# Group-wise first block and a reordered last block in a spectral mixing kernel

**Profile.** One profiled execution on the slowest core, in us unless ns is written; L12 is line 12 of the kernel. 1 busy time (PEld: TensorE's weight loads), 2 busy tenths in 40 slices (PEclk: granted clock), 3 DMA queues, 4 the chain that ended last, 5 costly groups with the idle time before them and its releaser, 6 DMA issues.

```text
span 481.4 us, 9808 instructions; the slowest of 8 cores (478.9 to 481.4 us)
## 1 busy us (share of the span) xinstructions
PE 446.9 (93%) x3992; PEld 364.6 (76%) x3992; DVE 292.9 (61%) x594; ACT 190.7 (40%) x368; POOL 93.3 (19%) x93
## 2 busy tenths in 40 slices
PE   2758999999999999999987899999999999999996
PEld 2758877688775897768753578888888888888885
DVE  0222356833578455683697578777777777777762
ACT  1222668635786557853794321122122112212210
POOL 2000000100001000000020244443443344344340
PEclk9899999999999999999998999999999999999999
DMA  7999148896458946787304479978888888885113
GB/s 202 328 338 340 62 152 274 261 277 232 147 206 252 280 191 181 259 285 261 85 6 176 117 209 304 293 236 244 243 257 261 251 253 232 234 229 201 72 58 133
DMA packets 49563, 103.76 MB, mean 216 GB/s; under 512 B 3056, under 2 KB 35824, under 8 KB 41584
## 3 DMA queue, kind: packets, MB, share of 16 engines
q1 hardware_dynamic: 49072, 102.08, 67.3%
q0 software_dynamic: 448, 1.06, 0.9%
HBM read 69.58 MB, written 33.55 MB: 214 GB/s over the span
## 4 chain that ended last, share of the span: by engine, by line
PE 80%; DVE 7%; DMA 6%; ACT 3%; issue 3%; SPq 1%; POOL 1%; DVEq 0%; POOLq 0%
PE ps L380 12%; PE ps L382 12%; PE ps L381 12%; PE ps L430 11%; PE ps L405 9%; PE ps L416 6%; PE ps L464 6%; PE ps L418 6%; PE ps L374 6%; DMA xbuf<-xw 6%; DVE E_lo L617 2%; PE ps L438 1%; ACT shrunk L534 1%; DVE V L632 1%; ACT E_hi L552 1%
## 5 line engine op out<-in xcount | busy, mean ns | idle before, releaser
L380 PE MATMUL ps<-u_hi,fuse_hi 128*128 128x512 f32 x256 | 100.8, 394 | 1.3 <-POOL u_lo L699 0.8
L382 PE MATMUL ps<-u_hi,fuse_lo 128*128 128x512 f32 x256 | 100.7, 393 | 0.0
L381 PE MATMUL ps<-u_lo,fuse_hi 128*128 128x512 f32 x256 | 100.7, 393 | 0.0
L405 PE MATMUL ps<-cst,xbuf 128*64 128x66 f32 x2048 | 71.9, 231 | 20.2 <-DMA xbuf<-xw 15.8
L405 PEld LDWEIGHTS ps<-cst,xbuf 128*64 128x64 f32 x2048 | 67.1, 144 | 29.2 <-issue 21.8
L699 POOL TENSOR_TENSOR u_lo<-fuse_raw,u_hi 128x512 fp32r<-128x512 f32 x32 | 41.8, 1306 | 106.0 <-ACT u_hi L499 93.7
L382 PEld LDWEIGHTS ps<-u_hi,fuse_lo 128*128 128x128 f32 x256 | 48.2, 188 | 10.7
L380 PEld LDWEIGHTS ps<-u_hi,fuse_hi 128*128 128x128 f32 x256 | 48.2, 188 | 10.4 <-issue 1.4
L381 PEld LDWEIGHTS ps<-u_lo,fuse_hi 128*128 128x128 f32 x256 | 48.2, 188 | 8.4
L699 POOL TENSOR_TENSOR u_lo<-modes,u_hi 128x512 fp32r<-128x512 f32 x32 | 41.3, 1290 | 67.2 <-ACT u_hi L499 52.9
L499 ACT ACTIVATE u_hi<-modes 128x512 fp32r<-128x512 f32 x32 | 20.2, 632 | 85.8 <-DVE modes L594 85.8
(11 more groups left out here) (49 smaller groups left out, 521.7 us busy)
## 6 DMA issues: line engine op xcount, KB each, us to landing
xbuf<-xw SPq DMA_DIRECT2D x31, 1024.0 KB, 9.5
et<-spill SPq DMA_DIRECT2D x64, 256.0 KB, 4.3
xbuf<-xp SPq DMA_DIRECT2D x16, 1024.0 KB, 9.0
out<-ot_even SPq DMA_DIRECT2D x8, 1024.0 KB, 6.8
spill<-E_hi SPq DMA_DIRECT2D x14, 512.0 KB, 6.6
spill<-E_lo SPq DMA_DIRECT2D x14, 512.0 KB, 6.8
out<-modes SPq DMA_DIRECT2D x7, 1024.0 KB, 7.1
xbuf<-xw SPq DMA_DIRECT2D x2, 512.0 KB, 8.0
```

What stands on the lines that cost most here:

```text
L380: mm(mix_out(o), w_hi, u_hi[m % 2][:, k, :], start=(k == 0), stop=False)
L381: mm(mix_out(o), w_hi, u_lo[m % 2][:, k, :], start=False, stop=False)
L382: return mm(mix_out(o), w_lo, u_hi[m % 2][:, k, :], start=False, stop=(k == CB - 1))
L405: last = mm(bank(n, i // 4)[h0:h0 + H // 2, (i % 4) * SN:(i % 4 + 1) * SN], xc[:, q % XB, c0 + i, h0:h0 + H // 2], f_w, start=True, stop=True)
```

**Old kernel.**

| | before |
|---|---|
| time, median of 3 runs | 500.84 us (484.29, 500.84, 501.25) |
| profiled execution, its own time | 483.18 us |
| its span, slowest core | 481.4 us |
| spans of the 8 cores | 478.9 to 481.4 us |
| PE busy | 446.9 us (93%) |
| DVE busy | 292.9 us (61%) |
| ACT busy | 190.7 us (40%) |
| POOL busy | 93.3 us (19%) |
| PE waited for DMA of xw, whole span | 15.8 us in 8 waits, longest 8.6 us |
| PE waited for the copies into V (`i1`), whole span | 5.2 us in 5 waits, longest 3.1 us |

**Computes.**

```python
Z = jnp.fft.rfft2(x, axes=(-2, -1), norm='ortho')            # x: 4 x 512 x 128 x 128, float32
Zr = jnp.transpose(Z.real.reshape(b, NB, BS, Hf, Wf), (0, 3, 4, 1, 2))   # NB = 8 groups of BS = 64 channels
Zi = jnp.transpose(Z.imag.reshape(b, NB, BS, Hf, Wf), (0, 3, 4, 1, 2))
hr, hi = _complex_linear(Zr, Zi, w1_real, w1_imag, b1_real, b1_imag)     # one 64 x 64 matrix per group
hr = jax.nn.gelu(hr, approximate=False)
hi = jax.nn.gelu(hi, approximate=False)
yr, yi = _complex_linear(hr, hi, w2_real, w2_imag, b2_real, b2_imag)
yr = _softshrink(yr, LAM)
yi = _softshrink(yi, LAM)
...
# the first 64 x 33 modes take yr, yi, the others keep Z
y = jnp.fft.irfft2(Zr_out + 1j * Zi_out, s=(h, w), axes=(-2, -1), norm='ortho')
y = jnp.einsum('oc,bchw->bohw', fuse_w, y)
return x + y
```

**Change tried.** In the first block the two groups of 64 channels are worked on one after the other: once the first 8 `s1` jobs are done, `s2`, `l1` and `l2` of the first group stand between the second group's `s1` jobs. An `s2` job then holds 16 modes of one group, and `l1` and `l2` jobs take two stretches of one group rather than one of both. Bw of the first block is laid out by group. In the last block the first tile's three `i2` jobs stand before `s2` 1, 2 and 3; the `mix` jobs are cut in two each (`mix` and `mix_next`) and spread, one of them ahead of `t` 4; one more `i2` (second tile, last block's channels) stands in the job list, which now holds all four of that tile's. The copies of one `i1` job are moved behind those of `t` 3.

```diff
-I2_BEFORE = (("l1", 2), ("l2", 2), ("l2", 3))
+FIRST_ORDER = (("s1", 8), ("s2", 0), ("s1", 2), ("s2", 1), ("s1", 2), ("l1", 0), ("s2", 2), ("l1", 1), ("l2", 0), ("s1", 2),
+               ("l1", 2), ("l2", 1), ("l2", 2), ("s1", 2), ("t", 0), ("next", 2), ("s2", 3), ("s2", 4), ("next", 2), ("l1", 3), ("s2", 5),
+               ("next", 2), ("l1", 4), ("l2", 3), ("next", 2), ("l1", 5), ("l2", 4), ("next", 2), ("l2", 5), ("t", 1), ("next", 2))
+I2_BEFORE = (("s2", 1), ("s2", 2), ("s2", 3))
...
-AHEAD = [(0, k) for k in range(FIRST)] + [(1, 0), (1, 1), (0, CB - 1), (1, 2)]
+L_PAIRS = 3
+
+
+def mlp_parts(cb, j):
+
+    return [(j // L_PAIRS, 2 * (j % L_PAIRS) + i) if cb == 0 else (i, j) for i in range(2)]
+
+
+def mlp_input(cb, j):
+
+    return j if cb == 0 else ((j + 1) * LN - 1) // KH // 8
+
+
+def results(cb, j):
+
+    if cb == 0:
+        return L_PAIRS * (j % 2) + j // 2 + 2 if j < T_JOBS - 1 else L_JOBS
+    return -(-min(16 * (j // 2 + 1), KW) * KH // LN)
+
+
+def s2_count(cb, j):
+
+    return cb * S2_JOBS + (cb > 0) + j + 1
+
+
+
+AHEAD = [(0, k) for k in range(FIRST)] + [(1, 0), (1, 1), (0, CB - 1), (1, 2), (1, CB - 1)]
...
-        for stage, j in MLP_ORDER:
+        for stage, j in FIRST_ORDER if cb == 0 else MLP_ORDER:
+            if cb == 0:
+                if stage == "s1":
+                    jobs += [job for _, job in zip(range(j), first_s1)]
+                elif stage == "next":
+                    jobs += some_s1(j)
+                else:
+                    jobs.append((stage, j, cb))
+                continue
...
-            jobs += [("i1", 0, cb), ("i1", 1, cb), ("t", 2, cb), ("t", 3, cb), ("t", 4, cb), ("i1", 2, cb)] + last_rows_back(cb)
-            jobs += [("mix", 0, cb)] + [("i2", j, cb) for j in range(FIRST, len(AHEAD))] + [("mix", 1, cb)]
+            jobs += [("i1", 0, cb), ("i1", 1, cb), ("t", 2, cb), ("t", 3, cb), ("mix", 0, cb), ("t", 4, cb), ("i1", 2, cb), ("i1", 3, cb)]
+            jobs += [("mix_next", 0, cb), ("i0", 0, cb), ("i2", FIRST, cb), ("i2", FIRST + 1, cb), ("mix", 1, cb), ("i2", FIRST + 2, cb)]
+            jobs += [("mix_next", 1, cb)] + [("i2", j, cb) for j in range(FIRST + 3, len(AHEAD))]
...
+        if stage == "mix_next":
+            slot_of.append(None)
+            before.append(None)
+            continue
...
+        if (stage, j, cb) == ("t", 3, CB - 1):
+            free = [free[0], free[2], free[3], free[1]]
...
+COPIES = list(JOBS)
+COPIES.remove(("i1", 1, CB - 1))
+COPIES.insert(COPIES.index(("t", 3, CB - 1)) + 1, ("i1", 1, CB - 1))
...
+        Bw_first = Bw[:, 0, :, :].rearrange("p m c -> p (m c)").rearrange("p (g m c) -> p g m c", g=2, c=BS)
+
+        def bw_out(cb, c0):
...
-                    wait_for(taken("s1", S1_JOBS - 1, cb))
+                    wait_for(taken("s1", S1_JOBS // 2 - 1 if cb == 0 and j < 3 else S1_JOBS - 1, cb))
...
+                    g, a = j // 3, j % 3
+                    if cb == 0 and a == 2:
+                        for r in range(2):
+                            last = mm(bank(n, r)[0:BS, 0:KH], Bw_first[:, g, KN, :], f_hr[:, r * KH:(r + 1) * KH], start=True, stop=True)
+                    else:
+                        for i in range(8 if cb == 0 else min(8, KW - 8 * j)):
...
-                    if (j, cb) == (2, CB - 1):
-                        raise_u(0, FIRST - 1)
-
-            for n, job in enumerate(JOBS):
-                if job == ("s1", S1_JOBS - 1, 0):
+
+            for job in COPIES:
...
+                if job == ("l1", 2, CB - 1):
+                    raise_u(0, FIRST - 1)
```

More of the change, by code:

```diff
@@ L72, in forward_jobs @@
     last = CB - 1
-    jobs = [("s1", j, 0) for j in range(S1_JOBS)]
+    jobs = []
+    first_s1 = iter([("s1", j, 0) for j in range(S1_JOBS)])
     def last_rows_back(cb):
@@ L106, in slots @@
     free, slot_of, before, user = [0, 1, 2, 3], [], [], {}
-    for n, (stage, _, _) in enumerate(JOBS):
+    for n, (stage, j, cb) in enumerate(JOBS):
+        if stage == "mix_next":
+            slot_of.append(None)
+            before.append(None)
+            continue
         slot = free.pop(0)
@@ L187, in spectral_mix, with pair @@
         ps = ctx.enter_context(nc.psum_tensor("ps", [P, 8, 512], fp32))
+        Bw_first = Bw[:, 0, :, :].rearrange("p m c -> p (m c)").rearrange("p (g m c) -> p g m c", g=2, c=BS)
+        def bw_out(cb, c0):
+            if cb == 0:
+                return Bw_first[:, c0 // BS, :, c0 % BS:c0 % BS + 4]
+            return Bw[:, cb % 2, :, c0:c0 + 4]
+        def pair(g, m):
+            return Bw_first[:, g, m:m + 2, :].rearrange("p m c -> p (m c)")
         def bank(n, half):
@@ L329, in _ @@
             for m in range(ETB, TILES):
[L331 to L334, removed]
+                last_read = TURN[m - ETB, CB - 1]
+                if last_read < len(AHEAD):
+                    sp.wait_ge(job_done, DONE["i2", last_read, CB - 1])
+                else:
+                    sp.wait_ge(i2_done, last_read + 1 - len(AHEAD))
                 for k in range(CB):
@@ L354, in taken @@
                 counts = {"s1": {"b_act": n, "b_dve": n}, "s2": {"z_act": n, "z_dve": n}, "l1": {"h_act": n}, "l2": {"y_act": n},
-                          "t": {"v_act": min(n, T_JOBS - 1), "v_dve": n}, "i0": {"e0_act": n}, "i1": {"e_dve": n}, "i2": {"u_ready": n}, "mix": {}}[stage]
+                          "t": {"v_act": min(n, T_JOBS - 1), "v_dve": n}, "i0": {"e0_act": n}, "i1": {"e_dve": n}, "i2": {"u_ready": n}, "mix": {}, "mix_next": {}}[stage]
+                if stage == "s2":
+                    return {"z_act": s2_count(cb, j), "z_dve": s2_count(cb, j)}
                 return {name: cb * PER[name] + v for name, v in counts.items()}
@@ L372, in inverse_w @@
                     pe.wait_ge(u_ready, turn - 1)
+                elif turn >= len(AHEAD):
+                    user = max(n for n in range(len(JOBS)) if SLOT[n] == I2_SLOTS[turn - len(AHEAD)])
+                    for name, v in taken(*JOBS[user]).items():
+                        pe.wait_ge(evac[name], v)
                 for h in range(TH):
@@ new lines, in forward_job @@
+                    if cb == 0 and a == 2:
+                        for r in range(2):
+                            last = mm(bank(n, r)[0:BS, 0:KH], Bw_first[:, g, KN, :], f_hr[:, r * KH:(r + 1) * KH], start=True, stop=True)
+                    else:
+                        for i in range(8 if cb == 0 else min(8, KW - 8 * j)):
+                            kw = 16 * a + 2 * i if cb == 0 else 8 * j + i
+                            o = bank(n, i // 4)[:, (i % 4) * P:(i % 4 + 1) * P]
+                            real_only = kw == KN
+                            re = pair(g, kw) if cb == 0 else Bw[:, cb % 2, kw, :]
+                            last = mm(o, re, f_hr, start=True, stop=real_only)
+                            if not real_only:
+                                im = pair(g, KW + kw) if cb == 0 else Bw[:, cb % 2, KW + kw, :]
+                                last = mm(o, im, f_hi, start=False, stop=True)
@@ L419, in forward_job @@
                 elif stage in ("l1", "l2"):
+                    parts = mlp_parts(cb, j)
                     if stage == "l1":
-                        layer, src = 0, modes[:, :, j * LN:(j + 1) * LN]
-                        wait_for(taken("s2", ((j + 1) * LN - 1) // KH // 8, cb))
+                        layer, src = 0, [modes[:, g, chunk * LN:(chunk + 1) * LN] for g, chunk in parts]
+                        wait_for(taken("s2", mlp_input(cb, j), cb))
                     else:
-                        layer, src = 2, hid[:, j % 2, :, :]
+                        layer, src = 2, [hid[:, j % 2, i, :] for i in range(2)]
@@ L429, in forward_job @@
                     for i in range(2):
-                        last = mm(bank(n, i)[:, 0:LN], mlp_w[:, cb % 2, layer + i, :], src[:, i, :], start=True, stop=True)
+                        last = mm(bank(n, i)[:, 0:LN], mlp_w[:, cb % 2, layer + parts[i][0], :], src[i], start=True, stop=True)
                 elif stage == "t":
                     wait_for({})
-                    if j % 2 == 0:
-                        pe.wait_ge(d_ready, cb * L_JOBS - (-min(16 * (j // 2 + 1), KW) * KH // LN))
+                    if j % 2 == 0 or cb == 0:
+                        pe.wait_ge(d_ready, cb * L_JOBS + results(cb, j))
                     cols = [(j % 2, 16 * (j // 2) + 2 * i) for i in range(8)] if j < T_JOBS - 1 else [(0, KW - 2), (1, KW - 2)]
@@ L447, in forward_job @@
                     last = inverse_w(*PIECES[j])
+                elif stage == "mix_next":
+                    for k in range(FIRST):
+                        last = mix(0, 2 * j + 1, k)
                 elif stage == "mix":
@@ L455, in forward_job @@
                         parts_ready(0, k)
-                    for o in (2 * j, 2 * j + 1):
-                        for k in range(FIRST):
-                            last = mix(0, o, k)
+                    for k in range(FIRST):
```

(54 more changed lines are left out.)

**Forecast.** TensorE, busy 93% of the span, was taken to bound the kernel, so only its idle time could be had. 5 + 1 + 6 - 1 = 11 us off 484.3 us gives 473 us, range 466 to 489 us.

**Outcome.** New time over old: 0.9846, so faster.

| | before | after |
|---|---|---|
| times | 484.29, 500.62, 500.84, 501.25 us | 476.25, 477.52, 477.99, 492.99 us |
| median | 500.73 us | 477.75 us |
| ratio after / before | | 0.9846, interval 0.9816 to 0.9876 |
| profiled execution, its own time | 483.18 us | 477.99 us |
| span, slowest core | 481.4 us | 476.2 us |

The kernel became 1.5% faster, about 7.5 us of 484. The two medians can't be divided by each other: the times around 500 and 493 us are executions in which the cores of one die got a lower clock, and the ratio leaves them out.

A forecast was written before the change was run, and what follows sets the result against it.

The forecast's parts named there:

- more than 2% faster: Whole kernel: the outcome given chance 0.63, against 0.34 for within 2% and 0.03 for slower by over 2%.
- I count 5.0 us: First block, from the fifth chunk on: s2, l1, l2 of the first group fill TensorE's waits for x, 5.0 us.
- up to 2 us of smaller gaps: First block, between the listed rows: smaller TensorE gaps may add up to 2 us; 1 us entered the sum.
- the added matmul time: Whole kernel: the change was said to add no matmul work worth counting.
- Forming the first tile's u earlier relieves VectorE, and a mix job fills the wait: Last block, i1's waits for copies into V: 4.4 us of waiting and 3.0 of slow clock, 6 us counted.
- its busy share: Last block: VectorE busy 9.39 of 10 us in the stretch where i1 waits for its copies into V.
- The 3.0 us for the slow clock: Last block, after the long wait: clock granted 0.66, eight matmuls take 6.66 us instead of 3.67.
- 1 us lost: Third early piece asks sooner for rows the block before has just spilled; 1 us lost.
- The wait of 1.60 us for spilled rows: Last block: this wait depends on a round trip through DRAM; none of it counted as gain.

The follow-up runs named there:

- the early pieces alone: Against the kernel before, only the first tile's three i2 jobs and their copies moved forward in the last block; ratio 1.0008 (0.9996 to 1.0021).
- the tail alone: Against the kernel before, last block's mix jobs cut and spread, one more piece, the three i2 jobs left in place; 478.67 us beside 483.12.

**Why the prediction was right in direction and too large.**

The forecast was 473 us, 11 us less than the lowest time before; the kernel took 477.75 us, by the ratio 7.5 us less. Faster was right, and the time lies in the range of 466 to 489 us, a wide one. But more than 2% faster had a chance of 0.63, and it was 1.5%.

**The main cause of the outcome.** The tail of the last block carries the larger part. There TensorE waited 3.10 us for VectorE's copies of a transpose, and on the slowest core its clock then fell, so that eight matmuls took 6.66 us. With one mix job put into that wait and one copy of VectorE put behind the copies of V, the wait is gone and the matmuls take 3.74 us. Over the eight cores the stretch from i1 job 2 of the third block to the end fell from 268.2 to 263.7 us. The last block's change alone made the kernel 5.2 us faster (ratio 0.9892), the first block's alone 3.6 us (0.9926); these two are uncertain by 1.4 us each.

**"I count 5.0 us" in the first block, and up to 2 us of smaller gaps: the step that failed.** The forecast took TensorE's gaps behind the fourth chunk of x for their worth, 5.0 us and 1 us for smaller ones, 6 us in all. Over the eight cores the stretch that holds them became 3.2 us shorter. The gaps themselves are all gone. On core 2, the slowest, they sum to 7.1 us before (1.20 + 2.02 + 0.26 + 0.91 + 1.78 + 0.97; the last two are not ended by a load, as the forecast had it for the 1.78, but by nothing that the profile shows), and the changed kernel waits for no load after its fourth chunk; from its first s2 to i1 job 2 it needs the same 67.0 us on all eight cores, where the old first block varies by 1.7 us from core to core. But the work put into the gaps brought costs of its own, and the forecast had no term for them; it put the added matmul time at nothing:

| core 2, end of the fourth chunk to i1 job 2 | before | after |
|---|---|---|
| length | 70.7 us | 67.6 us |
| TensorE idle | 8.2 us | 3.7 us |
| of that, waits that only one of them has | 7.1 us | 2.6 us |
| rest (length less idle) | 62.5 us | 63.9 us |

New waits take 0.57 + 0.49 + 0.53 + 1.02 = 2.6 us, and the same matmuls are busy 1.4 us longer: the s2 stage has 0.9 us of small matmuls for its last mode where it had two of the large ones, and there are more changes from one kind of job to another, as the timelines show; no run parts the two. 7.1 - 2.6 - 1.4 leaves 3.1 us. The other cores agree: over all eight the same stretch, from the end of the fourth chunk on, fell from 70.7 to 67.6 us. With both early transposes moved past their neighbouring jobs the new waits summed to 3.7 us, and with a pair of other jobs moved ahead of the second transpose to 2.5 us, while the stretch from the first s2 to i1 job 2 stayed at 67.2 us and at 66.9 us or more. So the waits are no accident of where one of these jobs stands. Ahead of the second group's transpose lies a chain of ScalarE's shrink (1.89 us for its four activations), two subtractions (0.89 us each) and the copies into V; before, the two early transposes needed three of the six mixer jobs only, now one of them needs five. That this chain is the reason is read from the timelines and was not run by itself.

Not all of the 3.1 us shows at the end of the block on that core. Its fourth chunk was done 2.7 us later in the profiled execution after than in that before, partly since its matmuls ran at the lower clock (3.49 us instead of 2.09). That is not the change's doing: over the eight cores the fourth chunk was done at 23.3 us before and 24.6 after, but the four kernels with the old first block have it at 23.3 to 24.2 and the four with the grouped one at 23.4 to 24.6.

**"Forming the first tile's u earlier relieves VectorE, and a mix job fills the wait", counted 6 us: the sum was about right, half of the reason was wrong, and that the sum came out is in part luck.** With the early pieces alone the kernel took 1.0008 of the time before, and the wait stayed at 3.09 us. With the tail alone, the pieces left where they were, the stretch from i1 job 2 of the third block to the end fell from 268.2 to 262.8 us. The part of the reason that held is the mix job in the wait, together with the one copy moved behind the copies of V; the two were not run apart. Between 250 and 260 us VectorE was busy 9.39 of 10 us before and 9.15 after: its busy share was no sign of what the early pieces could do, as in its last 9 us before the wait ended there was no piece of u to take away. The 3.0 us for the slow clock were those of the slowest core: in the same execution the same wait of 3.10 us cost the eight cores between nothing and 3.1 us, 1.7 on average.

**"1 us lost" for rows asked for too soon.** No such wait appears: after, TensorE waits for spilled rows once, ahead of the first tile's last piece. The early pieces have another price, 1.22 us ahead of a second-layer job and 0.73 us ahead of a transpose, while waits of 0.40 and 0.56 us for pieces went away.

**The wait of 1.60 us for spilled rows, of which none was counted.** It became 2.20 us. On six of eight cores the clock falls behind it, which takes back about 1.5 us: from i1 job 2 of the third block to the end these six need 264.0 to 264.3 us, the other two 262.6 and 262.7. So a part of the slow clock that left the tail came back 10 us later.

**What to carry to other kernels.**

The length of a gap is an upper bound for what filling it gives: add up the waits that the moved work brings and its longer busy time before you count it, here 4.0 of 7.1 us. Before relieving an engine that another one waits for, list what it does in the last microseconds before the wait ends; if what you mean to move isn't among it, the wait stays, however busy the engine is. What removed the wait here was independent work of the waiting engine put into it, with one copy taken out of the other engine's chain, and the granted clock stayed at 1.00 behind it. Read what a slow clock costs from all cores, not from the slowest alone.

**What the runs showed of the hardware.**

After waits of nearly the same length the granted clock differed from core to core of the same execution. Windows of the changed kernel, core 2 and then core 5, behind the wait for the spilled rows, which ended at 271.20 on core 2 and at 267.93 on core 5:

```profile
272.00:276.00 4.00, 4.00 (x15) 3.36 (x14) 1.83 (x6) 0.63 (x1) 1.43 (x2) 0.58 1.01 346
```

```profile
268.00:272.00 4.00, 3.67 (x21) 3.08 (x21) 2.56 (x8) 0.63 (x1) 1.70 (x2) 1.00 1.00 328
272.00:276.00 4.00, 3.30 (x16) 2.83 (x17) 3.93 (x11) 1.27 (x2) 2.24 (x3) 1.00 0.32 118
```

Core 2 waited 2.20 us and ran most of the 4 us from 272 on at the lower of the two levels (1.2 of 2.4 GHz); core 5 waited 2.10 us and kept 1.00. The length of this wait alone does not decide it: core 4 waited only 1.99 us, until 270.57, and was granted 0.63 from 272 to 276. Cores 2 and 7 of this run end 4.8 us apart (476.2 and 471.4), 3.4 us of it from before the first s2 and 1.4 us from behind i1 job 2 of the third block; the metric is that of the slowest. The Trainium skill, "TensorE: Matmul & The Clock Gate", section "Part 1: The HAM clock gate", describes a gate that passes half of the pulses when the engine has been idle and all of them once it has been busy; the trace of core 2 agrees, with 6.66 us behind the 3.10 us wait against 3.74 us without it for the same eight matmuls. Cores 0 and 6 of the kernel before had the same wait of 3.10 us and no fall behind it, 3.67 us for the eight.
